# Attention and gated feed-forward on one core: a longer probability ring, the last half batch split in two, fewer weight passes

## Chip, cores and metric

One core of a Trainium2 chip runs the whole layer. The metric is the device time of one execution in microseconds (us), lower is better. A difference of 2% is about what the timing of this kernel can tell from no change. Engines: TensorE (PE; PEld is its weight load), VectorE (DVE), ScalarE (ACT), GpSimd (POOL), SyncE (SP, which here only issues DMAs).

## Reference, cut to what matters

x is (4, 512, 256) in bf16, 16 heads of 16 columns, hidden size 704:

```python
x = x + attn(layernorm(x))        # causal; softmax over 512 keys
def attn(x):                      # all bf16
    q, k, v = split(x @ W_qkv + b_qkv)
    coef = einsum('bhqd,bhkd->bhqk', q, k) / 4 ; mask above the diagonal
    return (softmax(coef) @ v) @ W_out + b_out
x = x + ffn(layernorm(x))         # f32 weights: (wq - 128) * scale, wq int32
def ffn(x): return qlinear(silu(qlinear(x, wq_gate)) * qlinear(x, wq_up), wq_down)
```

## The kernel before

**Units.** Attention works in 64 units: batch b (4), half batch (query tiles 0 and 3, then 1 and 2, of 128 rows each), group g of 4 heads, one query tile. A unit is 4 heads by 128 queries by 128, 256, 384 or 512 keys (a query tile `qt` needs `qt` + 1 key blocks). Units of one half batch alternate between its two tiles. TensorE writes a unit's masked scores into PSUM (`scores`, 1, 2, 4 or 4 banks of a ring of 3); ScalarE copies them to the bf16 buffer `probs` (`scores_to_sbuf`, L354); VectorE finds each row's maximum by halving (`maximum`, `pair_maximum`); VectorE subtracts it (`subtract_max`, L596), or ScalarE does (L391) in units of tile 0; ScalarE takes the exponential (L362); VectorE sums (L605) and divides (L618); SyncE issues a DMA that transposes the probabilities into `probsT`; TensorE multiplies by V (`head_products`, L814). `probs` holds 4 pairs of units, so the copy of unit m first waits for the transpose of unit m - 8 (L349 to L350).

**Slots.** Every engine runs its own loop over the same slot number n, in order, and the engines meet only through semaphores. Slot n has the scores and the copy of unit n, the maximum of unit n - 2, the subtraction of n - 3, the exponential of n - 4, the sum and division of n - 6, the transposing DMA of n - 6 and the product with V of n - 9. What comes after attention hangs on the half batch c (8 of them, 8 units each): at slot 8c + 17 ScalarE takes the heads' result out of PSUM, then come a transpose (OT, 18), the output projection (W, 19), VectorE's bias and residual and second layer norm (res, slots 20 and 21), the transpose of the norm (FT, 22), six gate and up groups of 12 matmuls, one for each 128 hidden columns (gate, from 23), ScalarE's tanh one slot later, VectorE's `gate` and `hidden` two slots later, and six `down` steps of f32 matmuls (from 26) that add up in `ps_y`. `finish` (y, slot 33) adds the residual from PSUM, and SyncE stores. A gate and up group fills one of two banks; the group of step k waits until `hidden` of step k - 2 has read its bank. `down` of a half batch waits until `finish` of the one before has read `ps_y`.

**Around it.** Batch 0 is normed and projected ahead of the loop. The norm and projections of batch b + 1 run in slots 1 to 13 of batch b: statistics on VectorE, power on GpSimd, centring (L367) and scaling (L375) on ScalarE, save in batch 0, where VectorE does both (L477, L489), and in the last half batch's second norm, likewise. In the first slots the integer weights of gate and up are turned into three bf16 parts each: ScalarE converts to f32 in place (L407), copies to bf16 part 0 (L414), VectorE subtracts the part (L640), and so on twice more; for down ScalarE converts (L416, L418) and VectorE multiplies by the scale (L644, L646).

## Time and profile before

| | us |
|---|---|
| median of 2 runs | 367.41 (365.92 to 368.89) |
| the profiled execution's own time | 364.95 |
| its span, first to last instruction | 363.1 |
| VectorE busy | 317.5 (87%) |
| ScalarE busy | 266.7 (73%) |
| TensorE matmuls busy | 243.6 (67%) |
| GpSimd busy | 15.3 (4%) |
| mean granted TensorE clock | 0.828 of full |

Busy means that at least one instruction of the engine runs. All shares are means over stages that have different limits; the stages are told apart by windows of time.

### The profile page before, as it was taken

To read this page: it belongs to the slowest core of one execution; us is meant where nothing else is said; L and a number is where in the kernel's file an instruction comes from. 1 tells how busy PE (TensorE), PEld (TensorE's weight loads), DVE (VectorE), ACT (ScalarE), POOL (GpSimd) and SP (SyncE) were. 2 spreads that over 40 slices of the span, in tenths; PEclk is the share of its full clock that TensorE was granted. 3 is DMA by queue.
4 is the path that set the end of the run, shared out by engine and by line. 5 is a ranking of instruction groups with operands and counts; after the bars stand their busy time and mean duration, and the time that the engine had idled before them with its cause. 6 is when DMAs were issued, how large, how long until landed. Compare 5 with 4: busy or idle time off the path is not lost.

```text
span 363.1 us, 6576 instructions
## 1 busy us (share of the span) xinstructions
PE 243.6 (67%) x2064; PEld 169.2 (47%) x2064; DVE 317.5 (87%) x1523; ACT 266.7 (73%) x475; POOL 15.3 (4%) x22
## 2 busy tenths in 40 slices
PE   0645445664565877658759675958596766679996
PEld 0322122342232665435536554736465644557874
DVE  5666789999989899999898999999999999993642
ACT  1499999976898997866988987677799687253220
POOL 6010000000100000001000000000000000000000
PEclk9965565565555999898988998799989989899999
DMA  7700044443334444435244343544555334543000
GB/s 183 268 21 1 12 69 79 94 96 73 72 74 62 83 79 82 90 72 104 43 86 83 80 96 56 98 93 84 66 95 96 67 73 93 97 87 76 0 31 29
DMA packets 93155, 28.55 MB, mean 79 GB/s; under 512 B 85888, under 2 KB 92608, under 8 KB 93120
## 3 DMA queue, kind: packets, MB, share of 16 engines
q1 hardware_dynamic: 92096, 27.87, 38.3%
q10 hardware_dynamic: 1024, 0.27, 0.4%
q8 instruction: 16, 0.26, 0.3%
q14 instruction: 19, 0.16, 0.1%
HBM read 4.00 MB, written 2.10 MB: 17 GB/s over the span
## 4 chain that ended last, share of the span: by engine, by line
DVE 61%; ACT 17%; PE 14%; issue 3%; DMA 3%; POOL 1%; SPq 0%; ACTq 0%; DVEq 0%
DVE folded_sum L605 13%; DVE probs L618 11%; DVE probs L596 9%; PE ps_f L829 5%; ACT probs L354 4%; PE ps_y L842 4%; DVE fold_b L574 4%; DVE hid L632 3%; DVE gated L626 3%; ACT xn L375 3%; DVE stats L456 2%; DVE fold_c L577 2%; DVE minus_top L588 2%; ACT probs L391 2%; DVE fold_a L570 1%
## 5 line engine op out<-in xcount | busy, mean ns | idle before, releaser
L354 ACT CAST probs<-ps_s 128x512 bf16<-128x512 f32 (+1 forms) x176 | 85.7, 557 | 35.6 <-PE ps_s L800 17.1
L797 PE MATMUL ps_s<-k_alone,q_dense 128*128 128x128 bf16 (+3 forms) x256 | 73.7, 368 | 46.6 <-ACT probs L354 46.4
L362 ACT ACTIVATE probs<-probs 128x512 bf16<-128x512 bf16 (+1 forms) x64 | 82.0, 1282 | 2.4 <-DVE probs L596 1.9
L605 DVE SCALAR_TENSOR_TENSOR folded_sum<-probs 128x64 bf16<-128x64 bf16 (+3 forms) x256 | 67.3, 316 | 4.4 <-ACT probs L362 4.4
L618 DVE TENSOR_SCALAR probs<-probs,rtotal 128x128 bf16<-128x128 bf16 (+3 forms) x256 | 64.8, 293 | 0.1
L797 PEld LDWEIGHTS ps_s<-k_alone,q_dense 128*128 128x128 bf16 x256 | 26.9, 111 | 76.3 <-ACT probs L354 64.1
L829 PE MATMUL ps_f<-x1T,wg 128*128 128x256 bf16 (+1 forms) x288 | 42.3, 286 | 28.5 <-DVE hid L632 28.2
L842 PE MATMUL ps_y<-wd_i,hid 128*128 128x256 f32 (+1 forms) x192 | 54.7, 413 | 0.0
L596 DVE TENSOR_SCALAR probs<-probs,minus_top 128x512 bf16<-128x512 bf16 (+2 forms) x192 | 47.9, 310 | 0.0
L800 PE MATMUL ps_s<-mask,ident 128*128 128x128 bf16 x192 | 46.9, 254 | 0.0
L829 PEld LDWEIGHTS ps_f<-x1T,wg 128*128 128x128 bf16 (+1 forms) x288 | 27.1, 104 | 40.4 <-DVE hid L632 34.2
L829 PE MATMUL ps_f<-x1T,wu 128*128 128x256 bf16 (+1 forms) x288 | 41.2, 282 | 0.0
L842 PEld LDWEIGHTS ps_y<-wd_i,hid 128*128 128x128 f32 (+1 forms) x192 | 35.0, 201 | 7.1 <-issue 3.4
L399 ACT ACTIVATE tanh_g<-ps_f,half_gate 128x256 f32<-128x256 f32 (+1 forms) x48 | 23.8, 496 | 16.3 <-PE ps_f L829 16.3
L626 DVE SCALAR_TENSOR_TENSOR gated<-tanh_g,ps_f 128x256 f32<-128x256 f32 (+1 forms) x48 | 19.8, 413 | 15.7 <-ACT tanh_g L399 15.7
L814 PEld LDWEIGHTS ps_o<-v_all,probsT 128*128 128x128 bf16 x640 | 26.7, 101 | 11.7 <-issue 4.8
L829 PEld LDWEIGHTS ps_f<-x1T,wu 128*128 128x128 bf16 (+1 forms) x288 | 29.9, 104 | 3.9
L814 PE MATMUL ps_o<-v_all,probsT 128*128 128x16 bf16 x640 | 26.8, 173 | 1.2 <-ACT o_all L344 1.2
L299 POOL TENSOR_TENSOR dev<-veps,half 128x2 bf16<-128x2 bf16 (+1 forms) x12 | 10.0, 834 | 326.4 <-DVE minus_mean L472 326.4
L632 DVE SCALAR_TENSOR_TENSOR hid<-gated,both,ps_f 128x256 f32<-128x256 f32 (+1 forms) x48 | 22.7, 472 | 0.4
L800 PEld LDWEIGHTS ps_s<-mask,ident 128*128 128x128 bf16 x192 | 21.2, 111 | 0.6 <-issue 0.6
L605 DVE DVE_READ_ACCUMULATOR folded_sum<-probs 128x1 bf16 x256 | 20.8, 81 | 0.0
(89 smaller groups left out, 318.7 us busy)
## 6 DMA issues: line engine op xcount, KB each, us to landing
out<-y_out SPq DMA_DIRECT2D x8, 256.0 KB, 2.7
k_alone<-k_dense SPq DMA_DIRECT2D x64, 16.0 KB, 1.8
probsT<-probs SPq DMA_TRANSPOSE x64, 3.7
x_sb<-in_x SPq DMA_DIRECT2D x1, 768.0 KB, 9.0
wg_i<-in_wq_gate SPq DMA_DIRECT2D x1, 704.0 KB, 9.5
wu_i<-in_wq_up SPq DMA_DIRECT2D x1, 704.0 KB, 8.8
wd_i<-in_wq_down SPq DMA_DIRECT2D x1, 640.0 KB, 8.1
wqkv<-in_w_qkv SPq DMA_DIRECT2D x1, 384.0 KB, 6.7
```

What stands on the lines that cost most here:

```text
L354: nc.scalar.copy(unit_cols(m)[:, w * i:w * (i + 1)], ps_s[:, k % RING, 0:w]).then_inc(scores_out, 1)
L362: nc.scalar.activation(unit_cols(m), unit_cols(m), ACT.Exp, scale=SCALE).then_inc(exp_done, 1)
L596: done = nc.vector.tensor_scalar(v, v, minus_top[:, m % U, h:h + 1], None, ALU.add)
L605: done = nc.vector.scalar_tensor_tensor(folded_sum[:, h, 0:w], v[:, 0:w], 1.0, v[:, w:2 * w], ALU.mult, ALU.add, accum_out=total[:, m % U, ...
L618: done = nc.vector.tensor_scalar(v, v, rtotal[:, m % U, h:h + 1], None, ALU.mult)
L626: nc.vector.scalar_tensor_tensor(gated[0:HP[t], k % 2, :], tanh_g[0:HP[t], k % 2, :], 1.0, gate_up_bank(c, t)[0:HP[t], 0, :], ALU.add, ALU ...
L632: nc.vector.scalar_tensor_tensor(hid[0:HP[t], c % 2, t, :], gated[0:HP[t], k % 2, :], both[0:HP[t], t:t + 1], gate_up_bank(c, t)[0:HP[t], ...
L797: done = nc.tensor.matmul(bank[:, w * j:w * (j + 1)], q_dense[:, b % 2, h // 8, P * qt:P * qt + P], k_alone[:, b % 2, h, 0:w], start=(qt > ...
L800: done = nc.tensor.matmul(bank[:, w * (j + 1) - P:w * (j + 1)], ident[:, :], mask[:, 0, :], start=False, stop=True)
L814: done = nc.tensor.matmul(ps_o[:, TILES[i].index(qt), f:f + HD], probsT[:, m % XQ, (qt + 1) * h + kb, :], v_all[:, QT * b + kb, f:f + HD], ...
L829: done = nc.tensor.matmul(gate_up_bank(c, t)[0:h, j, :], w[:, p // KT, p % KT, P * t:P * t + h], x1T[:, c % 2, p % KT, :], start=(p == 0), ...
L842: done = nc.tensor.matmul(ps_y[:, q, :], hid[0:h, c % 2, t, P * q:P * q + P], wd[0:h, t, :], start=(t == 0 and q == 0), stop=(t == HT - 1) ...
```

## The change

- `probs` becomes a ring of five pairs of units (4 before); a unit's copy waits for the transposes of the units whose place overlaps its own (`RING_AFTER`), ten units back in the steady part.
- The last half batch (batch 3, tiles 1 and 2) becomes two parts of one tile each: tile 2 for all four head groups, then tile 1. There are 9 parts, of 8 units seven times and then of 4 and 4. A one-tile part runs three gate and up jobs of two hidden tiles each (24 matmuls of 128 columns in place of 12 of 256), and its y goes to a bank of the scores' PSUM.
- The last four parts have slots of their own (`LAST_SLOT`), mostly earlier ones; parts 6, 7 and 8 run VectorE's gate in the same slot as TensorE's group, and their second norm's centring and scaling are on VectorE.
- Weights: part 0 is converted straight from the integers to bf16; VectorE forms the remainder from the integers; ScalarE copies part 1, and VectorE writes part 2. Down's weights are converted and scaled by VectorE in one instruction.
- Batch 1's first norm is centred and scaled on VectorE, and units of tile 0 in batch 0 have their maximum subtracted on VectorE.
- VectorE waits for all feed-forward weights ahead of its loop. The loop has 83 slots (91 before).

```diff
-    TILES = ((0, 3), (1, 2))
+    PART = [(b, tiles) for b in range(B) for tiles in ((0, 3), (1, 2))][:-1] + [(B - 1, (2,)), (B - 1, (1,))]
+    NQ = [len(tiles) for _, tiles in PART]
+    FIRST = [G * sum(NQ[:c]) for c in range(C + 1)]
+    JOBS = [[(t,) for t in range(HT)] if nq == HQ else [(t, t + 1) for t in range(0, HT, 2)] for nq in NQ]
-    PAIRS = 4
+    PAIRS = 5
-    LAST = N + LAG_PV + 18
+    LAST = N + LAG_PV + 10
+    def sub_on_act(m):
+        return unit(m)[3] == 0 and m >= U
+    LAST_SLOT = {C - 4: {"heads_out": 57, "OT": 57, "W": 58, "res": 59, "FT": 61, "gate": 61, "down": 64, "y": 70},
+                 C - 3: {"heads_out": 65, "OT": 65, "W": 66, "res": 66, "FT": 68, "gate": 68, "down": 70, "y": 76},
+                 C - 2: {"heads_out": 69, "OT": 69, "W": 70, "res": 70, "FT": 73, "gate": 74, "down": 76, "y": 79},
+                 C - 1: {"heads_out": 74, "OT": 74, "W": 75, "res": 75, "FT": 77, "gate": 77, "down": 79, "y": 82}}
+    def jobs_at(n, name, late=0):
+        at = [(c, n - slot_of(c, name) - (late if c < C - 3 else 0)) for c in range(C)]
+        return [(c, k) for c, k in at if 0 <= k < len(JOBS[c])]
...
-        probs = sb("probs", [P, PAIRS, PAIR_COLS], bf16)
+        probs = sb("probs", [P, PAIRS * PAIR_COLS], bf16)
+        def y_bank(c):
+            return ps_y[:, :, :] if c < C - 2 else ps_s[:, c - (C - 2), 0:D].rearrange("p (q d) -> p q d", q=1)
...
             def scores_to_sbuf(m):
-                if m >= 2 * PAIRS:
-                    act.wait_ge(in_probsT[(m - 2 * PAIRS) % XQ], 16 * ((m - 2 * PAIRS) // XQ + 1))
+                for k in RING_AFTER[m]:
+                    act.wait_ge(in_probsT[k % XQ], 16 * (k // XQ + 1))
...
-                        nc.scalar.activation(whole, src[:, :, :], ACT.Copy, bias=-ZERO_POINT).then_inc(w_whole, 1)
-                            nc.scalar.copy(dst[:, part, :, :], whole).then_inc(w_whole, 1)
+                        nc.scalar.activation(dst[:, 0, :, :], src[:, :, :], ACT.Copy, bias=-ZERO_POINT).then_inc(w_parts, 1)
+                    if n == 4:
+                        act.wait_ge(w_rest, j + 1)
+                        nc.scalar.copy(dst[:, 1, :, :], rest).then_inc(w_parts, 1)
...
-                if b < B - 1 and r == NORM1_SLOT + 2:
+                if 0 < b < B - 1 and r == NORM1_SLOT + 2:
                     first_norm(b + 1, norm_scale)
...
+            def gate(c, job):
+                dve.wait_ge(tanh_done, HT * c + JOBS[c][job][-1] + 1)
+                if NQ[c] < HQ:
+                    dve.wait_ge(hid_ready, HT * c + JOBS[c][job][0])
...
             def rests(part):
+                    if part == 0:
+                        nc.vector.scalar_tensor_tensor(rest, src[:, :, :], -ZERO_POINT, w[:, 0, :, :], ALU.add,
+                                                       ALU.subtract).then_inc(w_rest, 1)
+                    else:
+                        nc.vector.tensor_tensor(w[:, 2, :, :], rest, w[:, 1, :, :], ALU.subtract).then_inc(w_rest, 1)
...
+            dve.wait_ge(in_ffn, 16 * 4)
+                gates = jobs_at(n, "gate", LAG_GATE)
+                if n == NORM1_SLOT + 2:
+                    first_norm(1, 5)
...
             def down(c, job):
+                        if c < C - 2 and c > 0:
+                            pe.wait_ge(y_done, c)
+                        if c >= C - 2:
+                            pe.wait_ge(scores_out, bank0[N])
```

## Rows read from the trace of the kernel before

**Rows 1.** The page, part 4: shares of the chain that ended last, by engine.

```profile
DVE 61%; ACT 17%; PE 14%; issue 3%; DMA 3%; POOL 1%; SPq 0%; ACTq 0%; DVEq 0%
```

**Rows 2.** Windows: stretch, length, busy (count) of PE, PEld, DVE, ACT, POOL; clock, DMA, GB/s.

```profile
...
18.00:62.00 44.00, 21.48 (x113) 10.19 (x114) 33.15 (x130) 41.40 (x67) 1.06 (x1) 0.56 0.19 33
62.00:316.00 254.00, 175.64 (x1601) 123.92 (x1599) 247.11 (x1264) 206.22 (x375) 6.48 (x8) 0.83 0.43 82
...
327.00:340.00 13.00, 12.38 (x120) 10.10 (x120) 5.52 (x14) 4.42 (x9) 0.00 (x0) 1.00 0.23 53
340.00:363.10 23.10, 19.51 (x128) 15.37 (x128) 10.49 (x31) 3.89 (x8) 0.73 (x1) 0.96 0.07 23
```

**Rows 3.** VectorE's waits from 18 to 62 us: total, times, longest.

```profile
DVE folded_sum L605 <- ACT probs L362: 4.4, 1, 4.4
DVE fold_a L568 <- ACT probs L354: 2.2, 1, 2.2
```

**Rows 4.** VectorE's waits from 62 to 316 us.

```profile
DVE gated L626 <- ACT tanh_g L399: 3.1, 2, 1.7
DVE p_sb L532 <- ACT p_sb L334: 2.1, 2, 1.5
```

**Rows 5.** ScalarE's wait for the ring, 62 to 316 us.

```profile
ACT probs L354 <- DMA probsT<-probs: 7.9, 6, 2.2
```

**Rows 6.** ScalarE's groups by shape, 18 to 62 us: count | busy us, mean ns.

```profile
L414 ACT CAST wu<-wu_i 128x1408 bf16<-128x1408 f32 x3 | 4.1, 1377 | 0.0
...
L391 ACT ACTIVATE probs<-probs,minus_top 128x128 bf16<-128x128 bf16 x12 | 3.9, 403 | 0.0
L375 ACT ACTIVATE xn<-centred,rdev 128x256 bf16<-128x256 bf16 x4 | 2.8, 817 | 0.0
...
L367 ACT ACTIVATE centred<-x_sb,minus_mean 128x256 bf16<-128x256 bf16 x4 | 1.7, 541 | 0.0
```

**Rows 7.** VectorE's groups by line over the whole span.

```profile
L640 DVE TENSOR_TENSOR wg_i<-wg_i,wg 128x1408 f32<-128x1408 f32 x2 | 3.3, 1626 | 0.7 <-ACT wg L414 0.6
...
L489 DVE TENSOR_SCALAR xn<-centred,rdev 128x256 bf16<-128x256 bf16 x6 | 2.0, 391 | 0.2
...
L477 DVE TENSOR_SCALAR centred<-x_sb,mean_r 128x256 bf16<-128x256 bf16 x6 | 1.3, 279 | 0.0
```

**Rows 8.** The chain that ended last: start us, us, what (own share without overlap).

```profile
61.30 0.65 DVE probs L618 x4
...
117.15 2.32 PE ps_f L829 x12
...
352.31 1.31 PE ps_f L829 x12
353.62 0.87 PE ps_y L842 x4
```

**Rows 9.** VectorE's timeline near the end: start us, us, instruction, [idle before].

```profile
325.87 0.98 DVE L618 TENSOR_SCALAR probs<-probs,rtotal 128x384 bf16<-128x384 bf16 x4
...
342.70 0.48 DVE L489 TENSOR_SCALAR xn<-centred,rdev 128x256 bf16<-128x256 bf16 x2
...
346.49 0.42 DVE L626 SCALAR_TENSOR_TENSOR gated<-tanh_g,ps_f 128x256 f32<-128x256 f32 x1 [2.48 <-ACT tanh_g L399]
346.95 0.48 DVE L632 SCALAR_TENSOR_TENSOR hid<-gated,both,ps_f 128x256 f32<-128x256 f32 x1
...
359.80 0.69 DVE L655 TENSOR_TENSOR y_out<-ps_y,x_sb 128x512 f32<-128x512 f32 x1 [2.42 <-PE ps_y L842]
```

**Rows 10.** TensorE's timeline near the end.

```profile
317.11 0.60 PE L765 MATMUL ps_x<-wout,oT 128*128 128x256 bf16 x4
...
327.10 0.38 PE L771 MATMUL ps_x<-ident,xn 128*128 128x128 bf16 x4 [1.37 <-ACT xn L375]
327.32 1.08 PE L842 MATMUL ps_y<-wd_i,hid 128*128 128x256 f32 x4
```

**Rows 11.** ScalarE's timeline: the projection's copy.

```profile
317.75 0.59 ACT L334 CAST p_sb<-ps_x 128x512 bf16<-128x512 f32 x1 [2.70 <-PE ps_x L765]
```

More of the change, by code:

```diff
@@ L697, in _ @@
                     add_residual(res[0]) if res[1] == 0 else second_norm(res[0], 3)
-                if gu:
-                    hidden(*gu)
+                for job in gates:
+                    hidden(*job)
                 if n in (3, 6):
@@ L729, in _ @@
                 sub = n - LAG_SUB
-                if 0 <= sub < N and unit(sub)[3] > 0:
+                if 0 <= sub < N and not sub_on_act(sub):
                     subtract_max(sub)
@@ L760, in after_attention @@
                 if name == "FT":
[L761 removed]
+                    pe.wait_ge(n2["done"], TILE0[c + 1])
                 if name == "W":
[L763 removed]
+                    for q in range(NQ[c]):
                         for k in range(KT):
@@ L833, in down @@
-            def down(c, t):
-                pe.wait_ge(hid_ready, HT * c + t + 1)
-                if t == 0:
-                    pe.wait_ge(wd_ready, 2)
-                    if c > 0:
-                        pe.wait_ge(y_done, c)
-                h = HP[t]
-                for q in range(HQ):
-                    done = nc.tensor.matmul(ps_y[:, q, :], hid[0:h, c % 2, t, P * q:P * q + P], wd[0:h, t, :],
-                                            start=(t == 0 and q == 0), stop=(t == HT - 1), skip_group_check=True)
-                if t == HT - 1:
-                    done.then_inc(y_ready, 1)
+                    pe.wait_ge(hid_ready, HID0[k - 1])
@@ new lines, in gate_up @@
+                for t in JOBS[c][job]:
+                    h = HP[t]
+                    for j, w in enumerate((wg, wu)):
+                        for p in range(PARTS * KT):
+                            done = nc.tensor.matmul(gate_up_bank(c, job, t, j), w[:, p // KT, p % KT, P * t:P * t + h],
+                                                    x1T[:, c % 2, p % KT, 0:cols], start=(p == 0),
+                                                    stop=(p == PARTS * KT - 1))
+                done.then_inc(gu_ready, 1)
@@ new lines, in down @@
+            def down(c, job):
+                for t in JOBS[c][job]:
+                    pe.wait_ge(hid_ready, HT * c + t + 1)
+                    if t == 0:
+                        pe.wait_ge(wd_ready, 2)
+                        if c < C - 2 and c > 0:
+                            pe.wait_ge(y_done, c)
+                        if c >= C - 2:
+                            pe.wait_ge(scores_out, bank0[N])
+                    h = HP[t]
+                    for q in range(NQ[c]):
+                        done = nc.tensor.matmul(y_bank(c)[:, q, :], hid[0:h, c % 2, t, P * q:P * q + P], wd[0:h, t, :],
+                                                start=(t == 0 and q == 0), stop=(t == HT - 1), skip_group_check=True)
+                    if t == HT - 1:
+                        done.then_inc(y_ready, 1)
@@ L859, in _ @@
                     mix_in(name, at)
-                if half_at(n, "gate", HT):
-                    gate_up(*half_at(n, "gate", HT))
-                if half_at(n, "down", HT):
-                    down(*half_at(n, "down", HT))
+                for job in jobs_at(n, "gate"):
+                    gate_up(*job)
+                for job in jobs_at(n, "down"):
+                    down(*job)
                 if 0 <= n - LAG_PV < N:
```

298 lines of the change are left out of this document (147 added, 151 removed).

## Prediction

> **What bounds the kernel now.** I read the engine shares of the chain that ended last first: three fifths of it run through VectorE [rows 1]. A share over the span says little, so I cut it into windows [rows 2]. From 18 to 62 us, the first slots, ScalarE is busy 41.4 of 44.0 us and VectorE only 33.2: here ScalarE is late. From 62 to 316 us VectorE is busy 247.1 of 254.0 us: nothing but less VectorE work, or those 6.9 us of idling, can shorten this stretch. After 327 us TensorE is busy 12.4 of 13.0 and 19.5 of 23.1 us, the rest being the last y and its store. VectorE's last attention instruction ends at 326.85 us, and 36.25 us of tail follow it to the end of the span at 363.1 [rows 9]. So there are three stages with three limits, and the change touches each.
>
> What VectorE waits for: at the start 4.4 us for the first exponential and 2.2 us for the copies of unit 1 [rows 3]; in the long middle 3.1 us for tanh and 2.1 us for the projection's copy [rows 4]. ScalarE waits 7.9 us for the ring of `probs` in the middle, in six pieces [rows 5], but ScalarE is not the bound there.
>
> **Start (slots 0 to 11).** Taken off ScalarE: four of six weight copies at 1.37 us (5.5), batch 1's centring and scaling (1.7 + 2.8), and the subtraction of three units of tile 0 within the window (3.9) [rows 6], 13.9 us in all, and down's conversion besides. That leaves under 28 us of work in 44: ScalarE no longer sets this stage. Put on VectorE: four centrings at 0.28 (1.1) and four scalings at 0.39 (1.6) [rows 7], and four units' subtractions, for which the nearest row is the division of the same shape at 0.65 us a unit [rows 8] (2.6, the last just behind the window). The full sum is 5.3 us; overlap of neighbours brings it to 5.1. The weight remainders stay four passes. Two of them now read int32 and two write bf16, forms that the trace does not have; the nearest row is the f32 pass at 1.63 us [rows 7]. I take that; the bounds are half of it (-3.3 us in all) and half as much again (+3.3).
> VectorE idles 10.85 us in this stage (44.0 - 33.15). The wait for unit 1's copies (2.2) stays, because the copies come behind two weight conversions as before. The other 8.65 us go if the first exponential is there when its sum is due: its subtraction is done near 31 us, and the sum stands behind other work until some 35. So the gain is 8.65 - 5.1 = 3.5 us, less 0.2 of start, **3.3 us**. It would be 5.5 if unit 1's wait went as well, and 1 if two to three waits came back. The new wait for all integer weights stands ahead of the whole VectorE queue; DMA traffic is nearly over by 18 us, when VectorE gets there, so I give it nothing (1 us if it is late, whole queue behind it).
>
> **Middle (slots 11 to 56).** VectorE's instructions are the same. The ring of five lets ScalarE's copies go two slots earlier, which ends the 7.9 us of waits, but VectorE only gains what it idled for that reason. The idling around batch changes comes from chains with TensorE's wait for `hidden` in them, which the ring does not touch. Bounds: 0 and 6.9 us [rows 2, 4]. I take **1.5 us**, because of the six ring waits [rows 5] only the first two, at the first change of batch, stand near a wait of VectorE.
>
> **Before VectorE's attention ends (slots 57 to 69).** Parts 5 and 6 come two and three slots earlier. By slot 69 VectorE has eight gate and hidden pairs of them in place of five. A pair is 0.42 + 0.48 us with overlap, 0.73 net [rows 9]: +2.2. Part 6's centring and scaling come over from ScalarE, 2 tiles each, 0.48 a pair with overlap [rows 9]: +0.8. These are 3.0 us of work. Then the waits, each with the attention work of units 60 to 63 queued behind it:
> (a) Slot 66: the bias of part 6 now stands in the slot of its projection; before, there was a slot between. `hidden` of slot 65 frees a bank; TensorE does the group (1.31), a down step (0.87) and a head product (0.3), then the projection, whose copy ends 1.23 us after it starts (317.11 to 318.34) [rows 8, 10, 11]: 3.7 us. VectorE has 2.4 us of work meanwhile: 1.3 lost.
> (b) Slot 68: part 6's first gate stands in the slot of its transpose and its group. From the start of the scaling to the start of the gate the last part took 346.49 - 342.70 = 3.8 us [rows 9], 3.4 behind the scaling itself, and VectorE has only two divisions and one gate to fill it (0.75): 2.65 lost.
> (c) Slot 69, second gate, behind the heads' copy and transpose of part 7: 0.3. The power on GpSimd for part 6 without its cover: 0.3.
> Sum 3.0 + 4.5 = **7.5 us later**. If the waits were hidden it is 3.0, if (a) and (b) each grow by a down step it is 9.3.
>
> **Tail.** From the end of attention on VectorE I follow the chain: 2.1 us until `finish` of part 5, for which TensorE's first down of part 6 waits (`ps_y`; before, there was a slot between); then 8.3 us of TensorE work (three groups 3.9, four downs 3.5, three head products and a transpose 0.9); then part 7's three jobs, two downs and one double down with 0.6 of waits, 7.1; then 3.3 while VectorE norms the last tile and ScalarE copies it; then part 8, with part 7's last downs: three jobs 3.9, 3.5 of downs, 0.9 of waits, 8.3; the y (0.45; half of [rows 9]) and the store (2.6, as now: 363.1 less the y's end at 360.49). Sum 32.1, say 32.2, against 36.25: **4.0 us less** after the end of attention. What is left out of the queue is two groups and two downs; what is put in are two bubbles of about 3 us. A job of 24 matmuls of 128 columns I take at the 1.31 us of 12 with 256 [rows 8]: four matmuls of 128 columns with their weight loads took 0.22 us (327.10 to 327.32), 0.055 each [rows 10].
>
> **Sum.** 363.1 - 3.3 - 1.5 + 7.5 - 4.0 = 361.8 us of span, 1.3 less. The profiled execution's own time is 364.95, so 363.65 on its scale. It lies 2.46 below the median of the two runs shown, so the forecast is **366.1 us**.
>
> **Rivals.** (A) Every wait of VectorE in the start and middle was ScalarE being late. Taking some 14 us off ScalarE early and the ring's waits later ends all of them: 5.5 and 6.9 in place of 3.3 and 1.5, 7.6 more, 358.5 us. For it: ScalarE is 94% busy at the start and waits for the ring just ahead of the first batch change. Against it: two of the three long waits in the middle come behind a group that waited for `hidden`.
> (B) Waits (a) to (c) do not hold VectorE, because TensorE and ScalarE have by then got ahead and the attention work behind is short: 4.5 us less, 361.6. Against it: the gates' order in the queue is fixed, and the transposes need VectorE's own norm.
> (C) Slower than before: 128-column matmuls are paced by their weight loads. Parts 7 and 8 have 144 of them. At the whole price of a 256-column one (1.31 / 12 = 0.109 us) that is 144 x 0.054 = 7.8 us; halfway, 3.9, which gives 370.0. It makes the kernel slower than before from 0.064 us a matmul on (1.3 / 144 over 0.055). Against it stand the four transposes [rows 10]; for it, that they are only four.
> The Trainium skill, "TensorE: Matmul & The Clock Gate", section "Back-to-back issue gap", says that in a real kernel the spacing of 128-column matmuls, each with its own weight load, is about 81 ns. By that page the estimate is 144 x 0.026 = 3.7 us more; the trace's transposes speak against it.
> (D) The bubbles of 2 to 3 us in the tail bring TensorE's clock down to its lower level (1.2 GHz). At the low clock a group took 2.32 us against 1.31 [rows 8]. If only the last part pays, that is three groups (3.0) and its downs (2.0): 371.1. For it: the start ran at 0.56 with gaps like these. Against it: the middle has gaps of 3 us and more and kept 0.83 [rows 2].
>
> **Chances.** Forecast 0.50; A 0.17; B 0.15; C 0.10; D 0.08. Faster by over 2% (below 360.1, about what the timing can tell from no change) is A and a little of B, 0.19; slower by over 2% needs D with C or a longer (a) and (b), 0.05; within, 0.76. The range goes from A's 358.5 to 371.5, a little past D: half of A, some of D and C's upper end are outside, under 2 in 10.
>
> **What would show it.** In the new profile: start, VectorE's windows near 37.8 busy of 40.7 us, no wait of 4.4 for the exponential, ScalarE under 30 busy; middle, no ScalarE wait for the transposing DMA; near slot 66 a wait of 1.3 on the projection's copy and near slot 68 one of 2.7 on tanh, ahead of sums that attention still needs; tail, 32 us behind the last division, with TensorE idle some 3 us for `y_out` and again ahead of the last transpose, and jobs of 24 short matmuls in 1.31 us. I am wrong if ScalarE still leads in the start (an exponential waits for its weight copy), if the waits (a) and (b) fall where VectorE has nothing urgent behind, or if short matmuls or the int32 passes cost much more than their nearest rows.

## The result, and the profile after

The changed kernel takes 377.43 us (median of 11 runs, 375.73 to 382.59); the kernel before, run beside it, 366.0 us (10 runs, 364.61 to 369.61). The ratio is 1.029 [1.025, 1.033]: slower, and outside my range of 358.5 to 371.5. The forecast on record was 366.1 us, no change. The profiled execution of the changed kernel took 378.5 us, of which 376.3 are its span; the span before was 363.1, so 13.2 us have to be found. Medians here count every run; a ratio, with its 95% interval in brackets, leaves out runs more than 1.5% above the fastest of their kernel and follows the means, so it can differ from the ratio of the medians by up to 0.4%.

First the windows: the first two stretches of [rows 2], the tail from where it now begins; and one more cut, in steps of 6 us, around the place where VectorE falls idle. Columns: stretch, length, busy (count) of PE, PEld, DVE, ACT, POOL; granted clock, DMA share, GB/s.

```profile
18.00:62.00 44.00, 24.73 (x155) 12.94 (x156) 40.55 (x168) 33.86 (x51) 1.05 (x1) 0.62 0.23 41
62.00:316.00 254.00, 175.96 (x1530) 124.19 (x1529) 243.25 (x1234) 195.93 (x357) 6.46 (x8) 0.82 0.41 79
...
341.30:376.30 35.00, 27.65 (x260) 22.42 (x260) 14.88 (x58) 7.05 (x21) 1.17 (x2) 0.95 0.11 31
...
306.00:312.00 6.00, 3.12 (x18) 1.77 (x16) 6.00 (x32) 1.31 (x2) 0.00 (x0) 0.71 0.56 107
312.00:318.00 6.00, 3.07 (x26) 2.43 (x27) 3.58 (x15) 0.58 (x1) 0.00 (x0) 0.50 0.15 28
318.00:324.00 6.00, 4.99 (x32) 3.52 (x30) 0.36 (x2) 2.88 (x6) 0.00 (x0) 0.65 0.47 108
```

The start went as the forecast said: VectorE nearly full (40.55 of 44.0), ScalarE down from 41.40 to 33.86. The last three rows are where it went wrong. From 312 to 324 us VectorE works 3.94 of 12 us, while attention is still unfinished, and TensorE stands at or near its lower clock (0.50 and 0.65). The waits of VectorE say what it waited for. Columns: what waited, on what, total us, times, longest. First 18 to 62 us, then 305 us to the end of attention; they answer to [rows 3, 4].

```profile
DVE fold_a L607 <- ACT probs L401: 2.9, 1, 2.9
...
DVE p_sb L572 <- ACT p_sb L379: 8.1, 1, 8.1
DVE gated L668 <- ACT tanh_g L447: 3.2, 2, 2.5
```

The wait for the projection's copy was forecast; its length was not (1.3 us). A copy that comes 8 us late has its cause further back, so I read TensorE's own order ahead of the projection. Start us, us, instruction, [idle before, releaser]:

```profile
305.15 1.13 PE L897 MATMUL ps_y<-wd_i,hid 64*128 64x256 f32 x4
...
308.41 1.37 PE L880 MATMUL ps_f<-x1T,wg 128*128 128x256 bf16 x6 [1.94 <-DVE hid L675]
309.57 1.49 PE L880 MATMUL ps_f<-x1T,wu 128*128 128x256 bf16 x6
314.16 2.05 PE L897 MATMUL ps_y<-wd_i,hid 128*128 128x256 f32 x4 [3.11 <-DVE y_out L700]
316.00 0.62 PE L862 MATMUL ps_o<-v_all,probsT 128*128 128x16 bf16 x16
...
317.77 1.49 PE L880 MATMUL ps_f<-x1T,wg 128*128 128x256 bf16 x6
319.05 1.49 PE L880 MATMUL ps_f<-x1T,wu 128*128 128x256 bf16 x6
320.33 1.92 PE L897 MATMUL ps_y<-wd_i,hid 128*128 128x256 f32 x4
322.04 0.50 PE L862 MATMUL ps_o<-v_all,probsT 128*128 128x16 bf16 x12
322.39 0.60 PE L813 MATMUL ps_x<-wout,oT 128*128 128x256 bf16 x4
```

and VectorE at the same place:

```profile
313.34 0.68 DVE L700 TENSOR_TENSOR y_out<-ps_y,x_sb 128x512 f32<-128x512 f32 x1
...
314.72 0.86 DVE L635 TENSOR_SCALAR probs<-probs,minus_top 128x256 bf16<-128x256 bf16 x4
...
323.64 0.42 DVE L572 TENSOR_TENSOR p_sb<-p_sb,bias_out 128x512 bf16<-128x512 bf16 x1 [8.06 <-ACT p_sb L379]
```

This is the whole story in two queues. The last down step of part 4 is the row at 305.15; the sums of part 4 lie complete in `ps_y` from then on. The next down step, the first of part 5, overwrites `ps_y`, so it needs `finish` of part 4 (`y_out`, L700). Part 5's `down` has moved from slot 66 to slot 64; part 4's `y` has kept slot 65 (its first slot 32, plus 33). So an instruction of TensorE's slot 64 waits for one of VectorE's slot 65, with all of VectorE's slot 64 queued ahead of that: until 314.0. Behind the held down step stand the next group and down step, the heads and the projection, now at the low clock, and at the end of that row VectorE's slot 66 waits for the projection of slot 66. In the kernel before `y` was in 65 and `down` in 66, and nothing of this could happen.

Where the 13.2 us arise can be seen from one instruction that occurs in every slot, VectorE's reciprocal. This table is worked out from the start of that instruction in each trace: for the kernel before its time, for the others the difference from it (us; below zero is earlier). The last column is the end of attention on VectorE.

```
slot              11     36     56     65     66     67     68     69    end
before, at      64.98 178.41 268.55 309.81 314.48 318.23 321.60 325.35 326.85
after           -3.65  -1.42  -1.11  +2.60 +11.41 +12.32 +15.24 +14.84 +14.4
e1_y4_slot64    -4.28  -4.29  -4.13  +0.24  +2.06  +2.97  +5.89  +5.48
e2_slots_as_b.  -4.17  -4.33  -4.30  -2.94  -2.94  -3.34  -1.78  -1.65
e3_no_split     -4.22  -4.47  -4.50  -4.50  -4.50  -4.51  -4.50  -4.50
e4_ring_only    +0.97  +2.85  +3.19  +4.50  +4.50  +4.50  +5.25  +5.26
```

In the changed kernel: 3.65 gained by slot 11; 1.9 lost in the single slot 36 (at slot 35 it still stood at -3.32); 3.7 lost over slots 57 to 65; 8.8 in slot 66; 2.9 in slot 68. The end of attention comes 14.4 us late. The tail behind it is 35.0 us in place of 36.25, so 13.2 in all.

### The profile page after: what moved, and what is told of

It reads as the page before. It is cut to its first block, busy times and chain, and to the rows that moved or that the text cites. A ratio compares the mean times of both kernels' runs of the same rounds, so it can differ in the third digit from the quotient of the medians.

```text
span 376.3 us, 6755 instructions
## 1 busy us (share of the span) xinstructions
PE 253.2 (67%) x2136; PEld 177.0 (47%) x2136; DVE 324.1 (86%) x1571; ACT 251.2 (67%) x451; POOL 15.7 (4%) x23
## 4 chain that ended last, share of the span: by engine, by line
DVE 57%; PE 22%; ACT 13%; issue 4%; DMA 1%; POOL 1%; SPq 0%; ACTq 0%; DVEq 0%
DVE folded_sum L644 12%; PE ps_f L880 10%; DVE probs L635 9%; DVE probs L657 8%; PE ps_y L897 6%; ACT probs L401 5%; DVE fold_b L613 3%; DVE hid L675 3%; DVE gated L668 3%; DVE stats L496 2%; DVE fold_c L616 2%; ACT xn L422 2%; DVE minus_top L627 2%; PE ps_s L845 2%; PE ps_s L897 2%
## 5 line engine op out<-in xcount | busy, mean ns | idle before, releaser
L409 ACT ACTIVATE probs<-probs 128x512 bf16<-128x512 bf16 (+2 forms) x64 | 82.0, 1281 | 17.9 <-DVE probs L635 17.5
L880 PE MATMUL ps_f<-x1T,wg 128*128 128x256 bf16 (+3 forms) x324 | 46.8, 287 | 28.2 <-DVE hid L675 26.2
L635 DVE TENSOR_SCALAR probs<-probs,minus_top 128x512 bf16<-128x512 bf16 (+3 forms) x208 | 50.9, 306 | 0.1
L880 PEld LDWEIGHTS ps_f<-x1T,wg 128*128 128x128 bf16 (+1 forms) x324 | 30.3, 109 | 40.3 <-DVE hid L675 30.6
L880 PE MATMUL ps_f<-x1T,wu 128*128 128x256 bf16 (+3 forms) x324 | 46.0, 284 | 0.0
L447 ACT ACTIVATE tanh_g<-ps_f,half_gate 128x256 f32<-128x256 f32 (+3 forms) x54 | 24.6, 467 | 26.4 <-PE ps_f L880 26.4
L668 DVE SCALAR_TENSOR_TENSOR gated<-tanh_g,ps_f 128x256 f32<-128x256 f32 (+3 forms) x54 | 20.3, 384 | 24.3 <-ACT tanh_g L447 24.2
L897 PEld LDWEIGHTS ps_y<-wd_i,hid 128*128 128x128 f32 (+1 forms) x168 | 32.9, 217 | 13.2 <-issue 9.3
L880 PEld LDWEIGHTS ps_f<-x1T,wu 128*128 128x128 bf16 (+1 forms) x324 | 32.7, 109 | 4.8
L343 POOL TENSOR_TENSOR dev<-veps,half 128x2 bf16<-128x2 bf16 (+2 forms) x13 | 10.5, 805 | 344.2 <-DVE minus_mean L512 344.2
L675 DVE SCALAR_TENSOR_TENSOR hid<-gated,both,ps_f 128x256 f32<-128x256 f32 (+3 forms) x54 | 23.3, 441 | 0.1
```

The lines of the kernel that those rows point to most:

```text
L409: nc.scalar.activation(unit_cols(m), unit_cols(m), ACT.Exp, scale=SCALE).then_inc(exp_done, 1)
L635: done = nc.vector.tensor_scalar(v, v, minus_top[:, m % U, h:h + 1], None, ALU.add)
L668: nc.vector.scalar_tensor_tensor(gated[0:HP[t], k % 2, 0:P * NQ[c]], tanh_g[0:HP[t], k % 2, 0:P * NQ[c]], 1.0, gate_up_bank(c, job, t, 0), ...
L675: nc.vector.scalar_tensor_tensor(hid[0:HP[t], c % 2, t, 0:P * NQ[c]], gated[0:HP[t], k % 2, 0:P * NQ[c]], both[0:HP[t], t:t + 1], gate_up_ ...
L880: done = nc.tensor.matmul(gate_up_bank(c, job, t, j), w[:, p // KT, p % KT, P * t:P * t + h], x1T[:, c % 2, p % KT, 0:cols], start=(p == 0 ...
L897: done = nc.tensor.matmul(y_bank(c)[:, q, :], hid[0:h, c % 2, t, P * q:P * q + P], wd[0:h, t, :], start=(t == 0 and q == 0), stop=(t == HT ...
```

## Experiments

The half batches and parts are numbered from 0, as in the code; in the changed kernel C is 9, so `C - 5` is part 4, `C - 4` part 5, and so on.

**One slot alone.** In the changed kernel the `y` of part 4 goes to slot 64, ahead of the down step that waits for it. Nothing else moves.

```diff
     def slot_of(c, name):
+        if (c, name) == (C - 5, "y"):
+            return 64
         return LAST_SLOT[c][name] if c in LAST_SLOT else FIRST[c] + HALF_SLOT[name]
```

> The changed kernel with one number changed: the finish of part 4 (the y of half batch 4, VectorE, and its store on SyncE) stands in slot 64 in place of 65, so that TensorE's first down of part 5 in slot 64 no longer waits for VectorE's slot 65. Theory 1 (the wait for ps_y holds TensorE a whole slot, lets its clock fall, and the projection's copy for slot 66 comes late): the wait of 8.1 us on p_sb shrinks to 1 to 3 us, and the time falls from 377.4 by 5 to 8 us, to 369.5 to 372.5. Theory 2 (what costs is that the residual of part 6 stands in the slot of its projection; TensorE was idle anyway): the p_sb wait stays above 6 us, and the time falls by less than 2 us.

Measured: 370.93 us (10 runs) beside 366.79 of the kernel before, 1.0125 [1.008, 1.017]. That is 6.5 us less than the changed kernel. TensorE's first down step of part 5, and VectorE's bias, in this run's trace:

```profile
305.44 0.83 PE L882 MATMUL ps_f<-x1T,wg 128*128 128x256 bf16 x6 [1.94 <-DVE hid L677]
306.11 1.33 PE L882 MATMUL ps_f<-x1T,wu 128*128 128x256 bf16 x6
307.24 1.91 PE L899 MATMUL ps_y<-wd_i,hid 128*128 128x256 f32 x4
...
310.55 0.82 PE L882 MATMUL ps_f<-x1T,wg 128*128 128x256 bf16 x6
...
311.86 1.03 PE L899 MATMUL ps_y<-wd_i,hid 128*128 128x256 f32 x4
...
313.04 0.60 PE L815 MATMUL ps_x<-wout,oT 128*128 128x256 bf16 x4
...
314.29 0.42 DVE L574 TENSOR_TENSOR p_sb<-p_sb,bias_out 128x512 bf16<-128x512 bf16 x1 [1.67 <-ACT p_sb L381]
```

The down step at 307.24 waits for nothing, and the bias waits 1.67 us in place of 8.06. The 1.67 is what my term (a) was about, and its size was 1.3. So 6.5 of the 11.4 us by which the change is slower hang on one slot number (6.0 by the ratios).

The two traces also say how a hold of 3.11 us becomes 6.39 us more of waiting on VectorE. From the start of slot 64's group to the start of the projection TensorE takes 13.98 us in the changed kernel (308.41 to 322.39) and 7.60 here (305.44 to 313.04). Of the 6.38 us between them 3.11 are the hold; the other 3.27 are the same matmuls running slower. The group behind the held step takes 2.56 us from its start to that of its down step, here 1.31, and the down step 1.71, here 0.87. So half of what the inversion costs in the wait is the lower clock. (The step at 307.24 is at the lower clock too, 1.91 us, behind 1.94 us of idling alone.)

**The slots of parts 5 and 6 as before.** The split of the last half batch, the ring and the start stay; parts 5 and 6 get the lags of the kernel before, and the last two parts follow as closely as that lets them.

```diff
-    LAST = N + LAG_PV + 10
+    LAST = N + LAG_PV + 13
-    LAST_SLOT = {C - 4: {"heads_out": 57, "OT": 57, "W": 58, "res": 59, "FT": 61, "gate": 61, "down": 64, "y": 70},
-                 C - 3: {"heads_out": 65, "OT": 65, "W": 66, "res": 66, "FT": 68, "gate": 68, "down": 70, "y": 76},
+    LAST_SLOT = {C - 4: {"heads_out": 57, "OT": 58, "W": 59, "res": 60, "FT": 62, "gate": 63, "down": 66, "y": 73},
+                 C - 3: {"heads_out": 65, "OT": 66, "W": 67, "res": 68, "FT": 70, "gate": 71, "down": 74, "y": 81},
...
```

(The others: gate, down and y of part 7 at 77, 79, 82, of part 8 at 80, 82, 85.)

> The changed kernel with parts 5 and 6 back in the slots of the kernel before (gate 63 and 71, down 66 and 74, res 60 and 68) and parts 7 and 8 three slots later for gate, down and y. Ring, weights, early norms and the split last half batch stay. Both theories: all the waits of slots 64 to 69 are gone, VectorE's last division ends about 1 to 2 us earlier than before (325 us), not 14 later. If splitting the last half batch is worth what I forecast for the tail (4 us), the time is 361 to 363; if the split is worth nothing, 364 to 366; if it costs (short matmuls, bubbles), 367 to 369.

Measured: 366.36 us (10 runs) beside 366.79, 0.9998 [0.9962, 1.0034]. The 4.6 us below the first experiment are the price of these earlier slots once the inversion is mended: the gates and `hidden` of part 5 come into slots where VectorE has no time over, and the waits (a) to (c) appear. (A later experiment gives part 6 one slot of distance and gets most of the 4.6 back.) The table shows them as the steps of e1 in slots 57 to 65, 66 and 68.

**No split.** The last half batch stays whole with the slots of the kernel before. What is left of the change is the ring of five, the start, and nothing else.

```diff
-    PART = [(b, tiles) for b in range(B) for tiles in ((0, 3), (1, 2))][:-1] + [(B - 1, (2,)), (B - 1, (1,))]
+    PART = [(b, tiles) for b in range(B) for tiles in ((0, 3), (1, 2))]
...
-    LAST = N + LAG_PV + 10
+    LAST = N + LAG_PV + 18
...
+    LAST_SLOT = {}
```

> The changed kernel without the split and without slots of its own: eight half batches in the slots of before; ring of five, weight passes, batch 1's norm and batch 0's subtractions as changed. My account of the start (3.65 us gained, 1.9 given back at slot 36 by TensorE's low clock): about 1.5 to 2 us faster than before, 364 to 364.5. Rival: the 3.65 us reach the end, 362.3. Second rival: the phase of the later slots shifts against the clock and all is given back, 366.

Measured: 361.8 us (4 runs) beside 366.79, 0.987 [0.981, 0.993], below my own expectation; the first rival came true. This is the best version found, and it beats both kernels. In the table it is a straight line: 4.2 us gained by slot 11, and 4.5 from there to the end of attention. So the split itself, even with its neighbours' slots as before, costs 4.6 us. In the traces these are 2.85 us before attention ends and 1.45 in the tail. The largest piece is a wait, seen in e2 alone:

```profile
317.53 0.42 DVE L572 TENSOR_TENSOR p_sb<-p_sb,bias_out 128x512 bf16<-128x512 bf16 x1 [1.56 <-ACT p_sb L379]
```

0.8 more is the centring and scaling of part 6 on VectorE; the other 0.5, and the 1.45 in the tail, I have not isolated.

**The ring alone.** The kernel before with one number changed.

```diff
-    PAIRS = 4
+    PAIRS = 5
```

> The kernel before with a ring of five pairs and nothing else. From the table of slots (nothing changed between slots 11 and 35 of the changed kernel beyond 0.2 us): no difference, within 0.7 us of before. Rival A of the prediction (the ring's waits cost VectorE): 1.5 us or more faster. Second rival: with the ring's waits gone ScalarE and TensorE run ahead and then idle longer, TensorE's clock falls at slot 36 and the kernel is 1.5 to 2 us slower.

Measured: 368.27 us (10 runs) beside 366.79, 1.003 [0.999, 1.008]: no difference beyond the noise. ScalarE's waits for the transposing DMA [rows 5] are gone from its trace, and the time does not fall. Its profiled execution is the slowest of the ten (370.17); the +1.5 in slot 36 and +1.3 just after slot 56 of the table are part of that, and e5's profile, also its slowest (365.32), has the same two steps.

**The start alone.** The version without the split, and with four pairs again.

```diff
-    PAIRS = 5
+    PAIRS = 4
```

> The kernel with no split and the slots of before, as in e3_no_split, but with four pairs in the ring: only the weight passes, batch 1's norm and batch 0's subtractions are changed against before. If the start is the whole gain of e3_no_split, this is the same, 361 to 362.5. Rival: the ring adds to it once ScalarE has room; then this is 1 us or more slower than e3_no_split, 363 or above.

Measured: 361.94 us (10 runs) beside 366.48, 0.990 [0.985, 0.994]. With five pairs it was 361.8. The ring is worth nothing here that these runs can tell, and the start alone carries the whole gain, 4.5 us (3.7 by the ratio).

**Earlier slots without the split.** The whole half batches 5 to 7, moved as early as the changed kernel moves its parts, with `y` of half batch 4 in slot 64 so that the inversion is not in it.

```diff
-    LAST_SLOT = {}
+    LAST_SLOT = {5: {"heads_out": 57, "OT": 57, "W": 58, "res": 59, "FT": 61, "gate": 61, "down": 64, "y": 71},
+                 6: {"heads_out": 65, "OT": 65, "W": 66, "res": 67, "FT": 69, "gate": 69, "down": 72, "y": 79},
+                 7: {"heads_out": 73, "OT": 74, "W": 75, "res": 76, "FT": 78, "gate": 79, "down": 82, "y": 89}}
```

> No split, ring of five, start as changed, and half batches 5 and 6 moved one to two slots earlier with the order kept right: the y of half batch 4 in slot 64 ahead of or with the first down of 5, one slot between a projection and its residual. If earlier slots take TensorE work out of the tail (two groups and two downs, 4.4 us, less what VectorE's attention ends later by), it is 1 to 3 us faster than e3_no_split: 359 to 361. Rival: VectorE is late by as much as the tail is shortened: 361 to 362.5.

Measured: 370.92 us (4 runs) beside 366.48, 1.013 [1.004, 1.022], 9.1 us above the same kernel without the moves, where I had expected 1 to 3 below it. VectorE loses about 5 us over slots 57 to 65 and the tail grows from 36.25 to 42.0 us. Just before the tail, which begins at 327.4, and again in it, TensorE runs dry:

```profile
325.44 0.58 PE L820 MATMUL ps_x<-ident,xn 128*128 128x128 bf16 x4 [3.81 <-ACT xn L423]
326.70 1.46 PE L881 MATMUL ps_f<-x1T,wg 128*128 128x256 bf16 x6 [0.68 <-ACT x1T L384]
...
349.28 0.38 PE L820 MATMUL ps_x<-ident,xn 128*128 128x128 bf16 x4 [1.99 <-DVE xn L530]
```

It idles 3.81 us, and then six matmuls take 1.46 us that took 0.83 at full clock in e1. In the tail its granted clock is 0.87 and its matmuls are busy 35.4 us, against 0.98 and 31.9 in the version without the moves, so the lower clock makes some 3.5 of the 5.7 us. My reading is that the work which would have covered the last chain had been done earlier; no run takes that apart. The split is not needed for this loss. But moving work forward is not a loss in every form, as the experiment with gaps will show.

**The inversion put into the kernel before.** If the mechanism is general, the kernel before must lose when its `y` of half batch 4 goes from slot 65 to 67, behind its down step in 66.

```diff
-            k = n - UH * c - HALF_SLOT[name]
+            k = n - UH * c - HALF_SLOT[name] - (2 if (c, name) == (4, "y") else 0)
```

> The kernel before with one number changed: the finish and store of half batch 4 two slots later (67 in place of 65), so that TensorE's first down of half batch 5 (slot 66) waits for VectorE's slot 67, as the changed kernel has it one half batch slot earlier. Theory 1: the same loss as undoing it gave, 4 to 8 us slower than before, 371 to 375, with TensorE idle 3 us or more ahead of that down and VectorE waiting for the copy of the projection in slot 68. Rival: the wait only costs in the company of the residual in the projection's slot; then within 2 us of before.

Measured: 368.57 us (10 runs) beside 366.48, 1.0095 [1.005, 1.014], 2.1 us slower. The down step waits for `y_out`, and the bias for the projection:

```profile
320.48 1.10 PE L842 MATMUL ps_y<-wd_i,hid 128*128 128x256 f32 x4 [3.63 <-DVE y_out L655]
...
323.37 0.43 DVE L532 TENSOR_TENSOR p_sb<-p_sb,bias_out 128x512 bf16<-128x512 bf16 x1 [2.58 <-ACT p_sb L334]
```

TensorE's 3.63 us become 2.58 on VectorE. In the slots, 0.6 us are even gained by slot 66 and 3.3 are lost in slot 68. The mechanism is there, but below my 4 to 8 us: by the medians it costs a third of what it costs in the changed kernel, by the ratios 3.5 us against 6.0. What makes the rest there? In the kernel before, the projection of half batch 6 stands in slot 67 and its bias in 68, two slots behind the held down step. I took that distance away as well.

**The projection one slot later, alone and with the inversion.** In the kernel before, the `W` of half batch 6 moves to slot 68, where its bias is added; then the same with `y` of half batch 4 at 67.

```diff
-                  [(UH * c + HALF_SLOT[name], name, c) for c in range(C) for name in ("OT", "W", "FT")])
+                  [(UH * c + HALF_SLOT[name] + ((c, name) == (6, "W")), name, c) for c in range(C) for name in ("OT", "W", "FT")])
```

> The kernel before with the output projection of half batch 6 one slot later (68), so that it stands in the slot of its residual, as part 6 does in the changed kernel. My term (a) of the prediction: VectorE waits 1.3 us (by the rows of before rather 2.5) for the projection's copy; 1 to 2.5 us slower than before, 367.5 to 369. Rival: VectorE's wait is hidden because TensorE bounds the tail: within 0.7 us.

> The kernel before with both edits: the y of half batch 4 two slots later (as in e7_before_y4_late, +2.1 us by medians) and the projection of half batch 6 in the slot of its residual (as in e10_before_w_res). If the two waits chain (TensorE held by VectorE's slot 67, VectorE then held by TensorE's slot 68), the p_sb wait is 7 us or more and the sum is larger than the parts: 6 to 9 us slower, 372.5 to 375.5. Rival: they add up, 3 to 4.5 us slower, 369.5 to 371.

Measured, beside 365.6 us of the kernel before: the projection alone 369.06 (4 runs), 1.011 [1.006, 1.016], 3.5 us; both 373.34 (4 runs), 1.021 [1.015, 1.027], 7.7 us. By the medians the parts sum to 2.1 + 3.5 = 5.6 us, by the ratios to 2.05% against 2.13% for both together. So it is not shown that the time of both is more than the sum. What is more than the sum is one wait. With both, the bias waits longer than with either alone (2.58 and 2.57; in the kernel before, not at all):

```profile
318.88 1.10 PE L842 MATMUL ps_y<-wd_i,hid 128*128 128x256 f32 x4 [3.63 <-DVE y_out L655]
...
320.12 1.32 PE L829 MATMUL ps_f<-x1T,wg 128*128 128x256 bf16 x6
...
322.52 1.61 PE L842 MATMUL ps_y<-wd_i,hid 128*128 128x256 f32 x4
...
325.42 0.42 DVE L532 TENSOR_TENSOR p_sb<-p_sb,bias_out 128x512 bf16<-128x512 bf16 x1 [6.23 <-ACT p_sb L334]
```

That is the pair of conditions of the changed kernel, made in the kernel before, and it gives a wait of the same order: 6.23 us against 8.06. The order in TensorE's queue explains it. With the inversion alone the projection stands ahead of the next group and escapes its time. With both it stands behind that group and a down step, which also run slower there: 2.40 and 1.44 us from start to start, against 1.32 and 0.86 in the run with the projection alone. These 1.7 us are nearly half of the 3.66 by which the wait grows over that run.

**The same gaps in the changed kernel.** With `y` of part 4 in slot 64, part 6's bias, transposes and gates go one slot later, and the last parts after them.

```diff
-                 C - 3: {"heads_out": 65, "OT": 65, "W": 66, "res": 66, "FT": 68, "gate": 68, "down": 70, "y": 76},
+                 C - 3: {"heads_out": 65, "OT": 65, "W": 66, "res": 67, "FT": 69, "gate": 69, "down": 71, "y": 77},
...
```

(Gate, down and y of part 7 at 75, 77, 80; of part 8 at 78, 80, 83; `LAST` one more.)

> As e1_y4_slot64 (split kept), and besides: the residual of part 6 a slot behind its projection (67), its transpose and gate in 69, its first down (71) a slot behind the y of part 5 (70), parts 7 and 8 one slot later from the gate on. If the three waits of the prediction (1.7 us on p_sb, 2.6 us of TensorE for y_out, and half of the tanh wait) come off the path: 2 to 4 us faster than e1's 370.9, 367 to 369. Rival (the waits only change place, as TensorE's own work bounds the tail): 370 to 371.5.

Measured: 368.11 us (10 runs, 364.53 to 371.19) beside 366.48, 1.001 [0.996, 1.006], 2.8 below the first experiment by the median and 4.2 by the ratio. By the ratio that is as fast as parts 5 and 6 in their old slots (0.9998). Part 5 stands as early here as in the changed kernel and part 6's gate two slots earlier than before, so earlier slots are no loss by themselves; nearly all of their price hangs on one slot of distance. In its trace VectorE loses nothing in slots 66 to 68 (0.05 us behind the kernel before at slot 65, 0.21 at 68) and 3.5 in slot 69: part of the wait moved with the gate. Its attention ends at 330.15 us and its tail is 32.25 us, 4.0 shorter than in the kernel before.

**Work for TensorE while it is held.** In the changed kernel, 12 matmuls of 256 columns in slot 64 ahead of the group and 20 ahead of the held down step, into a bank that nobody reads then. Nothing else moves. If the low clock behind the hold makes part of the 8 us, this takes it away.

```diff
+            def filler(count):
+                pe.wait_ge(x_read, USE["FT", C - 4] + 1)
+                for _ in range(count):
+                    nc.tensor.matmul(ps_x[:, 0:2 * P], ident[:, :], mask[:, 0:2, :].rearrange("p h k -> p (h k)"),
+                                     start=True, stop=True)
...
+                if n == 64:
+                    filler(12)
...
+                if n == 64:
+                    filler(20)
```

> The changed kernel with idle work on TensorE in slot 64: 12 matmuls of 256 columns ahead of the group and 20 ahead of the down that waits for the y of part 4, written to a PSUM bank that nobody reads there. They fill the 1.9 and 3.1 us in which TensorE waits. If half of the loss at slot 66 is the low clock that the waits bring (two groups at 2.5 us in place of 1.3, two downs at 1.7 in place of 0.87 behind it, some 3 to 4 us in all), the p_sb wait shrinks from 8.1 to 4 to 5 us and the time from 377.4 to 373 to 375. Rival (the clock has no part, only the order): p_sb wait 8 us, time unchanged or up to 1 us longer.

Measured: 378.83 us (4 runs) beside 365.6, 1.034 [1.028, 1.040]: not faster, against my 373 to 375. One window of its trace, as above:

```profile
306.00:312.00 6.00, 3.91 (x33) 3.29 (x32) 6.00 (x28) 0.00 (x0) 0.00 (x0) 1.00 0.46 68
```

and the timelines of TensorE and VectorE there:

```profile
306.81 2.35 PE L905 MATMUL ps_x<-mask,ident 128*128 128x256 bf16 x20
311.25 1.10 PE L897 MATMUL ps_y<-wd_i,hid 128*128 128x256 f32 x4 [2.09 <-DVE y_out L700]
...
313.89 1.48 PE L880 MATMUL ps_f<-x1T,wg 128*128 128x256 bf16 x6
...
318.85 0.42 DVE L572 TENSOR_TENSOR p_sb<-p_sb,bias_out 128x512 bf16<-128x512 bf16 x1 [6.17 <-ACT p_sb L379]
```

The clock stood at 1.00 where it had been 0.71, the down step took 1.10 us in place of 2.05, and the bias waited 6.17 in place of 8.06. In the trace the low clock is thus at least 1.9 of the 8 us; the filler did not take all of it away, for the group behind (313.89) still ran at the lower clock, 1.48 us for six matmuls. In the medians nothing shows, and the trace says where it may go: from slot 56 to the end of attention this run is 1.8 us shorter than the changed kernel, and its tail is 1.7 us longer (36.7 in place of 35.0, at a granted clock of 0.91 in place of 0.95). That its span is 3.1 us shorter comes from ahead of slot 57, where the edit changes nothing. Whether the filler brings on the lower clock in the tail I leave open: four runs, and the profiled one (374.97) is the fastest of them.

**A shorter tail without the split.** The best version, with the last half batch's steps closer together.

```diff
-    LAST = N + LAG_PV + 18
+    LAST = N + LAG_PV + 16
-    LAST_SLOT = {}
+    LAST_SLOT = {7: {"heads_out": 73, "OT": 73, "W": 74, "res": 74, "FT": 76, "gate": 77, "down": 80, "y": 87}}
```

> e3_no_split with the last half batch's chain after attention moved up by one to two slots (transpose 73, projection and residual 74, transpose 76, gate 77, down 80, y 87). TensorE is busy nearly all of the tail and its work is the same, so I expect 0 to 1 us less than e3_no_split, 361 to 362. Rival: the last projection and VectorE's norm come in ahead of groups of half batch 6 and hold TensorE, 1 to 3 us more.

Measured: 363.93 us (5 runs) beside 365.6, 0.995 [0.991, 0.9985]; above the 361.8 that the unchanged lags gave, as the rival said. The tail in its trace is 38.5 us in place of 36.25, and the group behind the last projection waits 2.19 us for `hidden`, where the one behind it in the version with the unchanged lags waits for nothing and the longest such wait between 320 and 345 us is 0.48:

```profile
334.58 0.83 PE L877 MATMUL ps_f<-x1T,wg 128*128 128x256 bf16 x6 [2.19 <-DVE hid L672]
```

Steps moved one slot closer to each other leave TensorE without work between them, here as in e6. Its busy time in the tail is the same in both versions (31.9 us), so all of the 2.25 us is idling.

## Why the prediction was wrong, step by step

**The account.** By medians, each step the difference of two kernels that differ in it (the kernel before had 365.6 to 366.8 in the four sets of runs): start -4.5; ring 0; split with the old slots +4.6; earlier slots of parts 5 and 6 +4.6; `y` of part 4 behind part 5's down +6.5. The sum is +11.2 against the measured +11.4; that it fits is no test, since the steps lead from one kernel to the other. The intervals of the ratios are 1.3 to 2.2 us either way, and by the ratios the steps are -3.7, -1.1, +4.7, +4.6 and +6.0. The +4.6 of the earlier slots is their price without a slot of distance: the version with gaps gives 4.2 of it back. I had forecast -1.3 in all.

**Start: right.** Forecast 3.3, 3.65 in the profile of the changed kernel, 4.2 to 4.3 in e1 to e3. The wait for the exponential is gone, the wait of unit 1 stayed (2.9 us; before 2.2 [rows 3]), and the integer passes cost what the nearest row said, 1.63. One sign did not come: I had ScalarE under 30 us busy, and it is 33.86 in the same 44 us, which now reach 3.65 us further into the work, and 31.19 up to 58.3 us. Here are the two new forms, from VectorE's groups between 18 and 62 us (count | busy us, mean ns):

```profile
L687 DVE TENSOR_TENSOR wg<-wg_i,wg 128x1408 bf16<-128x1408 f32 x1 | 1.6, 1620 | 0.0
L684 DVE SCALAR_TENSOR_TENSOR wg_i<-wg_i,wg 128x1408 f32<-128x1408 int32 x1 | 1.6, 1616 | 0.0
```

**Middle: wrong by its 1.5 us.** I wrote there that the chains with TensorE's wait for `hidden` make VectorE's waits, which the ring does not touch, and then credited two of the six ring waits all the same; the first half was right, and the value was 0. That the changed kernel's profile loses 1.9 us in slot 36 is something else: TensorE's clock. The same two instructions in the chain that ended last (start us, own share):

```profile
164.62 2.74 PE ps_f L880 x12
167.36 1.53 PE ps_y L897 x4
```

At full clock they are 1.31 and 0.87 [rows 8]. The profiles of e1, e2, e8 and e9, in which nothing ahead of slot 56 differs from the changed kernel, do not have it (-4.04 to -4.45 at slot 36); those of e4 to e7, e10 and e12 lose 1.3 to 1.7 us there. It belongs to the execution, not to the change.

**Before attention ends: the step that failed.** Forecast 7.5 us later, in the profile 15.5 (from -1.11 at slot 56 to +14.4). Term by term:
- The work, 3.0, and what is left over: 15.5 less the waits 8.06, 2.52 and 0.70 leaves 4.2. Part of the 1.2 too little is the order of the units in the split half batch, which e2 shows without the early slots (from -4.30 to -2.94 by slot 65).
- (a) 1.3 forecast, 8.06 measured. The chain that I summed (a group, a down step, a head product, the projection, its copy) began at `hidden` of slot 65, as if TensorE had reached it free. It had not. One question was missing, which I asked for part 6 (its down in slot 70, part 5's `y` in slot 70, 2.1 us in the tail) and not for part 5: where does the `finish` stand that frees `ps_y`? The diff holds the answer, 64 in the list and 32 + 33 = 65 in the lags, and the printed list of slots shows only the parts that were moved, not the one that stayed. With that put right, in e1, the term is 1.67, near the 1.3, so its mechanism was good. A second thing was left out: behind a hold the chain's matmuls run slower, and of the 6.39 us above 1.67 that is 3.27.
- (b) 2.65 forecast, 2.52 measured. (c) 0.3 forecast, 0.70 measured. GpSimd's 0.3: nothing.

```profile
334.87 0.42 DVE L668 SCALAR_TENSOR_TENSOR gated<-tanh_g,ps_f 128x256 f32<-128x256 f32 x1 [2.52 <-ACT tanh_g L447]
...
338.61 0.42 DVE L668 SCALAR_TENSOR_TENSOR gated<-tanh_g,ps_f 128x256 f32<-128x256 f32 x1 [0.70 <-ACT tanh_g L447]
```

**Tail: forecast 32.2, measured 35.0.** The chain was the right one: 2.3 us until the first down step of part 6, held for `finish` of part 5 (I had 2.1), its work to the start of part 7 8.4 (8.3), part 7's jobs 7.6 (7.1), the norm 3.0 (3.3), the y and the store 2.6 (3.05). Off by 2.8 us was the last part: 11.1 from its first group to its last down step's end, forecast 8.3 and no idling in it. TensorE's rows:

```profile
343.58 1.10 PE L897 MATMUL ps_y<-wd_i,hid 128*128 128x256 f32 x4 [2.63 <-DVE y_out L700]
...
352.21 0.49 PE L880 MATMUL ps_f<-x1T,wg 128*128 128x128 bf16 x6
352.54 0.50 PE L880 MATMUL ps_f<-x1T,wu 128*128 128x128 bf16 x6
352.88 0.50 PE L880 MATMUL ps_f<-x1T,wg 128*128 128x128 bf16 x6
...
361.85 0.27 PE L819 MATMUL ps_x<-ident,xn 128*128 128x128 bf16 x2 [1.98 <-DVE xn L529]
...
363.37 0.84 PE L880 MATMUL ps_f<-x1T,wg 128*128 128x128 bf16 x6
364.01 0.84 PE L880 MATMUL ps_f<-x1T,wu 128*128 128x128 bf16 x6
364.65 2.02 PE L897 MATMUL ps_s<-wd_i,hid 128*128 128x256 f32 x4
```

At 363.37 and 364.01 six short matmuls take 0.64 us from start to start, at 352.21 and 352.54 they take 0.33; the down step behind them takes 2.02 instead of 1.10. That is rival D's mechanism, in place for some 3 us, behind an idle stretch of 1.98 us; it costs about 1.5 of the 2.8 (2 x 0.31 for the groups, 0.9 for the down step). The rest of the 2.8 is idling beyond the 0.9 that I gave these waits. The forecast tail can be had: with the gaps of e8 it is 32.25 us, at a granted clock of 1.00 and with 1.12 us of waiting for `y_out` in place of 2.63. But attention ends 7.8 us later there than without the split, so nothing is won in all. With the old slots, in e2, the tail is 37.7 us, longer than the 36.25 of the unsplit kernel. My error was to price the tail as a stage of its own: how long it is depends on how much of TensorE's work is done before attention ends. That the last chain of norm, transpose, group, gate and down, which the split has twice, sets what remains is my reading; no run isolates it.

**The rivals.** A falls with e4 and e5: the start gave 4.5 of its 5.5 us, the middle nothing measurable of its 6.9. B falls with the waits (a) and (b), which hold VectorE in full. C is refuted: the twelve matmuls between 352.21 and 352.88 take 0.67 us, 0.056 each; the Trainium skill, "TensorE: Matmul & The Clock Gate", section "Back-to-back issue gap", gives about 81 ns for such pairs, and the measurement decides. D is partly true, as above. The rival that came true is none of the four: the down step of slot 64 waiting for the `y` of slot 65.

## What to carry to other kernels

When steps are moved between slots of in-order engines, list for each wait of each moved step the slot of the instruction that releases it, those of unmoved neighbours too, and compare the two numbers; a release in a later slot than the wait holds both queues. Price such a hold by what the other engine wants next and by what stands ahead of it in the held queue: alone the hold cost 2.1 us by the medians (3.5 by the ratios), and with a second tight wait, which alone cost 3.5 to 4, it was 7.7. Add the lower clock behind the hold, which made half of the growth of the wait here. One slot of distance between a step and its user was worth some 4 us. And price a shorter tail together with the stage in front of it: the version with the 4 us shorter tail was 1.4% slower than the one without the split.

## What the runs showed of the hardware

The same instructions get TensorE's low clock in one execution and not in the next: the group and down step of slot 36 took 2.74 + 1.53 us in the changed kernel's profile and 1.48 + 0.86 before, and the group took 1.33 us in e1, whose instructions up to there are those of the changed kernel; the runs of one kernel spread from 364.53 to 371.19 us in e8, the slower ones with a lower mean granted clock (0.81 to 0.82, against 0.84). A difference of 2 us between two profiles can be that alone. Matmuls of 128 columns, each with its own weights, ran at 0.056 us, half the 0.109 of one with 256 [rows 8], so at full clock splitting a group's work in two cost TensorE nothing here. VectorE's pass over int32 data took as long as the one over f32 (1.62 us for 1408 elements), and writing bf16 made it no shorter.
